# Group normalisation statistics finished for four channel pairs at a time, with a ring of eight loaded pairs

**Profiler page.** The page is one execution under the profiler, slowest core; times in us unless marked ns, Lnnn a source line. Parts: engine busy times, 40 slices in busy tenths (PEclk is TensorE's granted clock), DMA queues, the critical chain, the costliest instruction groups (busy, mean ns, idle before and its releaser), DMA issues.

```text
span 1847.8 us, 25289 instructions
## 1 busy us (share of the span) xinstructions
PE 1696.5 (92%) x8352; PEld 866.1 (47%) x8352; DVE 1362.4 (74%) x1979; ACT 1303.9 (71%) x1814; POOL 1298.9 (70%) x1120
## 2 busy tenths in 40 slices
PE   2989989978886699999999999999999999999998
PEld 1434434444444355455555555555555544444443
DVE  7687777888888999778789999778789844433121
ACT  1578888877777799777778899677778962234442
POOL 1577777767777788887877788787777883335663
PEclk8999999989998899999999999999999999999999
DMA  3122222367762336677753337677732269963432
GB/s 115 35 84 88 94 89 92 109 238 260 267 223 96 98 109 204 239 258 257 247 177 120 116 126 241 232 268 257 247 105 98 98 219 344 347 211 123 128 111 85
DMA packets 225490, 316.58 MB, mean 171 GB/s; under 512 B 17776, under 2 KB 159312, under 8 KB 225360
## 3 DMA queue, kind: packets, MB, share of 16 engines
q1 hardware_dynamic: 225360, 314.96, 50.2%
HBM read 179.77 MB, written 134.74 MB: 170 GB/s over the span
## 4 chain that ended last, share of the span: by engine, by line
PE 69%; DVE 14%; ACT 8%; issue 7%; POOL 2%; DMA 0%; ACTq 0%; SPq 0%; DVEq 0%
PE psum L990 31%; PE psum L935 12%; PE psum L946 12%; PE psum L969 10%; ACT L494 2%; DVE trf L727 2%; DVE pol L750 2%; ACT Z L469 2%; DVE Z L721 1%; PE psum L957 1%; DVE bst L566 1%; ACT sq L483 1%; DVE sq L739 1%; ACT trf L495 1%; PE psum L972 1%
## 5 line engine op out<-in xcount | busy, mean ns | idle before, releaser
L990 PE MATMUL psum<-conv_in,convw 128*128 128x512 f16 x2880 | 644.2, 380 | 9.1 <-DVE outs L773 6.0
L990 PEld LDWEIGHTS psum<-conv_in,convw 128*128 128x128 f16 x2880 | 278.1, 97 | 369.7 <-issue 38.6
L946 PE MATMUL psum<-Grow,split 128*128 128x512 f16 x1536 | 368.2, 391 | 31.9 <-DVE Z L721 24.4
L353 POOL TENSOR_TENSOR conv_in<-x1t,conv_in 128x520 f16<-128x520 f32 x192 | 239.8, 1278 | 82.5 <-ACT conv_in L507 82.5
L969 PE MATMUL psum<-Gcol,Z 128*128 128x254 f16 (+1 forms) x2208 | 277.5, 273 | 3.5 <-issue 3.2
L513 ACT ACTIVATE outs<-psum,gn 128x512 f32<-128x512 f32 x128 | 99.1, 774 | 252.0 <-PE psum L990 185.3
L935 PE MATMUL psum<-arena,mixw 128*128 128x512 f32 x512 | 248.3, 614 | 24.2 <-issue 24.2
L373 POOL TENSOR_TENSOR sq<-sq,pol 128x512 f32<-128x512 f32 x128 | 169.9, 1327 | 142.9 <-ACT sq L490 142.8
L946 PEld LDWEIGHTS psum<-Grow,split 128*128 128x128 f16 x1536 | 152.1, 103 | 217.6 <-issue 58.4
L969 PEld LDWEIGHTS psum<-Gcol,Z 128*128 128x128 f16 x2208 | 214.9, 98 | 68.5 <-issue 36.0
L483 ACT ACTIVATE sq<-trf 128x512 f32<-128x512 f32 x256 | 146.9, 622 | 133.3 <-DVE trf L734 78.3
(11 more groups left out here) (160 smaller groups left out, 2526.7 us busy)
## 6 DMA issues: line engine op xcount, KB each, us to landing
pol_dram<-pol SPq DMA_DIRECT2D x128, 512.0 KB, 2.9
arena<-pol_dram SPq DMA_DIRECT2D x128, 512.0 KB, 5.5
x1t<-x_dram SPq DMA_DIRECT2D x64, 640.0 KB, 4.7
raw<-x SPq DMA_DIRECT2D x64, 512.0 KB, 4.3
arena<-x SPq DMA_DIRECT2D x128, 256.0 KB, 5.3
x_dram<-arena SPq DMA_DIRECT2D x256, 128.0 KB, 2.7
out<-outs SPq DMA_DIRECT2D x256, 128.0 KB, 2.4
Zmid<-Z SPq DMA_DIRECT2D x184, 2.0 KB
```

Source lines behind the costliest of these rows:

```text
L353: ins = G.tensor_tensor(conv_in[:, k % 2, 1, rows], x1t[:, k % 2, rows], conv_in[:, k % 2, 0, rows], ALU.subtract)
L946: ins = T.matmul(psum[:, f, :], split[:, k, xt, f, c, kb, :], Grow[:, gt, kb].rearrange("p i r -> p (i r)"), start=(kb, xt, gt) == terms[0 ...
L990: ins = T.matmul(psum[:, 5 + n, :], convw[:, b % 2, wt, (0, 2, 1)[n], kx, :], conv_in[:, k % 2, xt, blocks, 4 - kx:4 - kx + W], start=(kx, ...
```

**Starting point.**

| stretch, us | PE busy | DVE busy | ACT busy | POOL busy | granted clock |
|---|---|---|---|---|---|
| 90 to 320 (full-table steps) | 209.78 | 179.45 | 195.14 | 170.76 | 0.99 |
| 320 to 540 (first image's mixing) | 190.71 | 189.26 | 169.77 | 156.81 | 0.95 |
| 540 to 750 (first convolution steps in its second half) | 172.61 | 195.22 | 179.99 | 172.03 | 0.92 |
| 750 to 1000 | 247.84 | 199.28 | 188.05 | 194.06 | 0.99 |
| 1000 to 1250 | 242.50 | 223.02 | 211.32 | 203.02 | 0.99 |
| 1250 to 1430 | 176.74 | 152.67 | 141.11 | 138.55 | 1.00 |
| whole span | 1696.5 | 1362.4 | 1303.9 | 1298.9 | 0.972 |

**Reference program.**

```python
def _gn(v, G=16, eps=1e-5):
    g = v.reshape(B_, G, C_ // G, H_, W_)
    m = jnp.mean(g, axis=(2, 3, 4), keepdims=True)
    s = jnp.var(g, axis=(2, 3, 4), keepdims=True)
    return ((g - m) / jnp.sqrt(s + eps)).reshape(v.shape)

# layer 0: a fractional Fourier transform of rows and columns, magnitude and angle, then a 64 -> 32 channel mix
x = x + _L0_conv_ref(_gn(x), L0_conv_alpha, L0_conv_w)
# layer 1: a 5x5 convolution with reflected borders, 32 -> 32 channels
x = x + _L1_conv_ref(_gn(x), L1_conv_weight)
```

**Patch.** The pairs are put into sets: the first four sets have two pairs each, the other fourteen have four, 18 sets in place of 32. A set's aggregates, sums, root and scale are worked out in one go on up to four columns. The factor 0.5 behind the root's refinement is folded into the variance (0.25 ahead of the root), so a round has one link less. The ring holds eight pairs, so loads are issued four channels earlier; statistics from channel 16 on are taken 14 steps ahead in place of ten. The output tile `outs` lies in the memory of `Gfull`, and its first writer waits until the last full-table matmul is done.

```diff
-    RAWS = 6
+    RAWS = 8
-    LINKS1 = 7
+    LINKS1 = 6
+    SMALL = 4
-        outs = sb("outs", [P, 2, 2, W])
+        outs = Gfull[:, :, :, :, :].rearrange("p t k i n -> p (t k i n)").bitcast(F32)[:, 0:4 * W]\
+            .rearrange("p (h j w) -> p h j w", h=2, j=2)
-        bst1 = sb("bst1", [P, 8, 6])
-        mv1 = sb("mv1", [P, 2, 2])
-        gw1 = sb("gw1", [P, 4, 2])
-        gn1 = sb("gn1", [P, 2, 4])
+        bst1 = sb("bst1", [P, 16, 6])
+        mv1 = sb("mv1", [P, 4, 2])
+        gw1 = sb("gw1", [P, 4, 4])
+        gn1 = sb("gn1", [P, 2, 8])
-        def group_at(n, first):
-            s, r = divmod(n - first, 4)
-            return s if r == 0 and 0 <= s < NGROUP else None
+        def set_of(p):
+            return p // 2 if p < 2 * SMALL else p // 4 + SMALL // 2
+        def set_pairs(s):
+            return range(2 * s, 2 * s + 2) if s < SMALL else range(4 * s - 2 * SMALL, 4 * s - 2 * SMALL + 4)
+        def stats_at(n):
+            return [m for m, small in ((n + 10, True), (n + 14, False)) if 8 <= m < NCH and (m < 4 * SMALL) == small]
+        def set_at(n, first):
+            p, r = divmod(n - first, 2)
+            return set_of(p) if r == 0 and 0 <= p < NPAIRS and p == set_pairs(set_of(p))[0] else None
...
-                if n % 2 and 2 * RAWS <= n + 13 < NCH:
-                    load_raw((n + 13) // 2)
+                if n % 2 and 2 * RAWS <= n + 17 < NCH:
+                    load_raw((n + 17) // 2)
...
             def normalise_pair(p):
-                pool.wait_ge(S["link1"], (p // 2 + 1) * LINKS1)
+                pool.wait_ge(S["link1"], (set_of(p) + 1) * LINKS1)
...
             def rows_out(k, h):
                 act.wait_ge(S["cv_mm"], 3 * k + 2 * h + 1)
+                act.wait_ge(S["s2_mm"], WIDE)
...
             def mean1(s):
+                g, mean, var, _, work1 = work_of(s)
                 dve.wait_ge(S["st1_p"], 2 * s + 1)
-                V.tensor_copy(mean, sums1[:, 0:4:2])
-                V.tensor_copy(var, sums1[:, 1:4:2]).then_inc(S["st1_read"], 1)
+                V.tensor_copy(mean, sums1[:, 0:2 * g:2])
+                V.tensor_scalar(var, sums1[:, 1:2 * g:2], 0.25, None, ALU.mult).then_inc(S["st1_read"], 1)
                 dve.wait_ge(S["st1_read"], s + 1)
-                link1(V.tensor_tensor(work1, mv1[:, :, 0], mean, ALU.subtract), s, 1)
-                V.tensor_tensor(work1, work1, work1, ALU.mult).then_inc(S["st1_v"], 1)
+                link1(V.tensor_tensor(work1, mv1[:, 0:g, 0], mean, ALU.subtract), s, 1)
+                V.scalar_tensor_tensor(work1, work1, 0.25, work1, ALU.mult, ALU.mult).then_inc(S["st1_v"], 1)
...
             def scale1(s):
-                k = 2 * (s % 2)
+                g, mean, var, root1, work1 = work_of(s)
+                k = set_pairs(s)[0] % 8
                 dve.wait_ge(S["st1_a"], s + 1)
                 link1(V.reciprocal(work1, root1), s, 2)
                 link1(V.tensor_tensor(work1, work1, var, ALU.mult), s, 3)
                 link1(V.tensor_tensor(work1, work1, root1, ALU.add), s, 4)
-                link1(V.tensor_scalar(work1, work1, 0.5, None, ALU.mult), s, 5)
-                link1(V.reciprocal(gn1[:, 0, k:k + 2], work1), s, 6)
-                V.scalar_tensor_tensor(gn1[:, 1, k:k + 2], mean, -1.0, gn1[:, 0, k:k + 2], ALU.mult, ALU.mult)\
+                link1(V.reciprocal(gn1[:, 0, k:k + g], work1), s, 5)
+                V.scalar_tensor_tensor(gn1[:, 1, k:k + g], mean, -1.0, gn1[:, 0, k:k + g], ALU.mult, ALU.mult)\
                     .then_inc(S["link1"], 1)
...
-                if group_at(n, -3):
-                    scale1(group_at(n, -3))
-                if 8 <= n + 10 < NCH:
-                    channel_stats(n + 10)
+                if set_at(n, -3):
+                    scale1(set_at(n, -3))
+                for m in stats_at(n):
+                    channel_stats(m)
```

More of the change, by code:

```diff
@@ L43, in frft_conv_kernel @@
     NPAIRS = NCH // 2
-    NGROUP = NPAIRS // 2
     NU = H // (2 * Q)
@@ L138, in row_halves @@
             return raw[:, m // 2 % RAWS, m % 2].rearrange("p k (f w) -> p f k w", f=2)
-        def group_at(n, first):
-            s, r = divmod(n - first, 4)
-            return s if r == 0 and 0 <= s < NGROUP else None
+        def set_of(p):
[4 more added lines that the diff above has]
+            return [m for m, small in ((n + 10, True), (n + 14, False)) if 8 <= m < NCH and (m < 4 * SMALL) == small]
+        stats_order = list(range(8)) + [m for n in range(FIRST, NCH) for m in stats_at(n)]
+        def set_at(n, first):
+            p, r = divmod(n - first, 2)
+            return set_of(p) if r == 0 and 0 <= p < NPAIRS and p == set_pairs(set_of(p))[0] else None
         def units_at(n):
@@ L176, in frft_conv_kernel @@
         x1_blocks = x1_dram.rearrange("b (c q) k w -> b c q k w", q=Q)
-        sums1 = psum[:, 4, 0:4]
-        sums1_sq = psum[:, 4, 4:6]
+        sums1 = psum[:, 4, 0:8]
+        sums1_sq = psum[:, 4, 12:16]
         sums2 = psum[:, 4, 8:12]
@@ L335, in normalise_pair @@
             def normalise_pair(p):
-                pool.wait_ge(S["link1"], (p // 2 + 1) * LINKS1)
+                pool.wait_ge(S["link1"], (set_of(p) + 1) * LINKS1)
                 a = raw[:, p % RAWS].rearrange("p c k w -> p (c k w)")
-                G.tensor_scalar(a, a, gn1[:, 0, p % 4:p % 4 + 1], gn1[:, 1, p % 4:p % 4 + 1], ALU.mult, ALU.add)\
+                G.tensor_scalar(a, a, gn1[:, 0, p % 8:p % 8 + 1], gn1[:, 1, p % 8:p % 8 + 1], ALU.mult, ALU.add)\
                     .then_inc(S["norm_done"], 1)
@@ L404, in root_of_variance1 @@
                 act.wait_ge(S["st1_v"], 3 * s + 3)
-                A.activation(gw1[:, 1, :], gw1[:, 0, :], ACT.Sqrt).then_inc(S["st1_a"], 1)
+                g = len(set_pairs(s))
+                A.activation(gw1[:, 1, 0:g], gw1[:, 0, 0:g], ACT.Sqrt).then_inc(S["st1_a"], 1)
             act.wait_ge(S["setup_v"], 1)
@@ L523, in _ @@
                     folded_table_minus()
-                if group_at(n, -3):
-                    root_of_variance1(group_at(n, -3))
+                if set_at(n, -3):
+                    root_of_variance1(set_at(n, -3))
                 if stat2_at(n, 3) is not None:
@@ L565, in channel_stats, with work_of @@
                 dve.wait_ge(S[f"raw_in{p % RAWS}"], loads(p, RAWS))
-                V.bn_stats(bst1[:, m % 8, :], raw[:, p % RAWS, c].rearrange("p k w -> p (k w)")).then_inc(S["st1_bn"], 1)
-            mean, var, root1, work1 = gw1[:, 2, :], gw1[:, 0, :], gw1[:, 1, :], gw1[:, 3, :]
+                V.bn_stats(bst1[:, m % 16, :], raw[:, p % RAWS, c].rearrange("p k w -> p (k w)")).then_inc(S["st1_bn"], 1)
+            def work_of(s):
+                g = len(set_pairs(s))
+                return g, gw1[:, 2, 0:g], gw1[:, 0, 0:g], gw1[:, 1, 0:g], gw1[:, 3, 0:g]
             def spread1(s):
-                dve.wait_ge(S["st1_bn"], 4 * s + 4)
-                for g in range(2):
-                    k = 4 * (s % 2) + 2 * g
+                last = 2 * set_pairs(s)[-1] + 1
+                dve.wait_ge(S["st1_bn"], 1 + max(stats_order.index(m) for m in range(last + 1)))
+                for g, p in enumerate(set_pairs(s)):
+                    k = 2 * p % 16
                     ins = V.bn_aggr(mv1[:, g, :], bst1[:, k:k + 2, :].rearrange("p c s -> p (c s)"))
@@ L577, in mean1 @@
             def mean1(s):
+                g, mean, var, _, work1 = work_of(s)
                 dve.wait_ge(S["st1_p"], 2 * s + 1)
-                V.tensor_copy(mean, sums1[:, 0:4:2])
-                V.tensor_copy(var, sums1[:, 1:4:2]).then_inc(S["st1_read"], 1)
+                V.tensor_copy(mean, sums1[:, 0:2 * g:2])
+                V.tensor_scalar(var, sums1[:, 1:2 * g:2], 0.25, None, ALU.mult).then_inc(S["st1_read"], 1)
                 dve.wait_ge(S["st1_read"], s + 1)
-                link1(V.tensor_tensor(work1, mv1[:, :, 0], mean, ALU.subtract), s, 1)
-                V.tensor_tensor(work1, work1, work1, ALU.mult).then_inc(S["st1_v"], 1)
+                link1(V.tensor_tensor(work1, mv1[:, 0:g, 0], mean, ALU.subtract), s, 1)
+                V.scalar_tensor_tensor(work1, work1, 0.25, work1, ALU.mult, ALU.mult).then_inc(S["st1_v"], 1)
             def var1(s):
+                g, _, var, _, _ = work_of(s)
                 dve.wait_ge(S["st1_p"], 2 * s + 2)
-                ins = V.scalar_tensor_tensor(var, sums1_sq, EPS, var, ALU.add, ALU.add)
+                ins = V.scalar_tensor_tensor(var, sums1_sq[:, 0:g], 0.25 * EPS, var, ALU.add, ALU.add)
                 ins.then_inc(S["st1_v"], 1)
             def scale1(s):
-                k = 2 * (s % 2)
+                g, mean, var, root1, work1 = work_of(s)
+                k = set_pairs(s)[0] % 8
                 dve.wait_ge(S["st1_a"], s + 1)
@@ L838, in _ @@
                     pad_x1(chunk_at(n, 2))
[L839 to L842, removed]
+                if (set_at(n, -5) or 0) > 1:
+                    mean1(set_at(n, -5))
+                if set_at(n, -4):
```

(13 more changed lines are left out.)

**Predicted.** The prediction took the limit to vary by stretch: ScalarE and VectorE alternating, TensorE until rounds hold up VectorE, VectorE around 600 us, then a TensorE with little idle time. 7.5 + 15.2 + 3.1 + 2 - 2.4 = 25.4 us gave 1824 us, range 1808 to 1838.

**Outcome.** New time over old: 0.976, so faster.

The changed kernel takes 1805.62 us (median of 4 runs, 1803.34 to 1807.06) against 1849.69 us; the ratio is 0.976, with a 95% interval of 0.9744 to 0.9777. It is 44 us faster, where 25.4 us were forecast. The profiled execution took 1806.39 us, its span is 1804.6 us.

The account below looks back on a forecast made before the run.

Parts of the forecast that it names:

- the late rounds: From 750 to 1430 us TensorE idles only 13 us, so eight dropped rounds bring hardly more than their TensorE sums, about 2 us.
- the steps around 600 us: VectorE is on the chain for nearly everything; dropping the round whose scale holds it gains 3.1 us, its mean not counted.
- the full-table steps: From 90 to 320 us, ScalarE and VectorE alternate on the chain; three dropped rounds at 2.5 us each gain 7.5 us.
- the first mixing: First image's mixing steps: a round holds up VectorE and the bank the next mix needs; two dropped (steps 41, 49) gain 15.2 us.
- Statistics doubled in four early steps: Steps 2 to 5 carry two statistics each because they start four channels earlier, at 0.60 us: a loss of 2.4 us.
- The way in which it could have ended slower: GpSimd's fold and normalisation, which stay, made the long steps; only doubled statistics' 2.4 us count: 1851.8 us; slower by over 0.2%: 0.04.

**Why the prediction was right in direction and too small.**

The cause of the 44 us. A round of statistics is a chain of small operations, most of them on VectorE, with two sums on TensorE between them, and VectorE is on the chain of waits in many steps. The change makes the rounds fewer and shorter. Dropping 14 of 32 rounds, with each round as long as before, took the kernel to 1814.5 us, against 1850.92 us for the kernel before on the same chip: 36.4 us. Shortening each of the 32 rounds by one operation, with none dropped, took it to 1830.85 us: 20 us. Both together gave 1805.6 us. The ring of eight pairs and the place of the output tile gave nothing beyond the scatter of 2 us: with them, all 32 rounds and the shorter round it was 1830.6 us.

Two terms of the forecast's sum of 25.4 us failed: the shorter round, which stood in it at nothing, and the late rounds, which stood in it at 2 us. A third, for the steps around 600 us, was too small by the mean that it left out. The terms for the full-table steps and for the first mixing were too large for the rounds dropped there, and made up for some of that.

The term that was missing: the shorter round. The change folds a factor of 0.5 into another operation, and the prediction gave that no price and did not say why. It is worth 20 us alone and 8.9 us on top of the dropped rounds. The operation itself took 341 ns in the mean, 10.9 us in 32 rounds. But it also made the last operation of the scale come due, in the full-table steps, 0.13 us after GpSimd had begun an addition of 1.27 us, behind which a 128x2 operation took 1.16 us instead of 0.16 us. One operation less lets it through ahead of GpSimd there; over all 32 rounds the last operation fell from 27.5 to 10.5 us. What would have shown it ahead of time was in the profile before: the same kind of operation on two columns (SCALAR_TENSOR_TENSOR) took 149 ns in the mean in one line, where one of its operands lies in PSUM, and 860 ns in another, where both lie in SBUF, and their size can't explain the difference.

"The remaining eight rounds bring hardly more than their sums on TensorE, about 2 us": this failed too. From step 63 on the change gains 15.1 us. With the eight late rounds put back the kernel took 1813.1 us, 7.5 us more, 7.0 us of it in the steps 85 to 91 and 117 to 123. For the other six rounds the argument held. It was an average over 680 us with 13 us of TensorE idle time, and two short places with another limit were hidden in it: there the second normalisation is worked out by dependent operations on VectorE too, and its sums wait on TensorE for VectorE's reads. With only the dropped rounds' dependent operations put back on VectorE, 3.3 us of the 7.0 us came back in these places, with only their sums and reads 3.5 us. Of the other 7.6 us the shorter rounds gain 5.1 us when nothing else is changed; 2.5 us stay open, about as much as one step there (the 70th) scatters over the eight kernels measured, 14.6 to 17.7 us.

"Around 600 us VectorE is on the chain; the scale holds it 3.1 us, its mean not counted": the mechanism was right, the size was not. Steps 53 to 63 gain 9.1 us, 7.6 us of it with rounds dropped alone. Of these 7.6 us the step with the scale and the one behind it (57 and 58) have 2.7 us, close to the forecast; the steps 54 to 56, in which the mean and the round's sums fall, have 4.6 us: TensorE waited 9.2 us in one go for VectorE to read the round's first sum, before it could write the second normalisation's.

"7.5 us from three rounds in the full-table steps": the stretch gained 7.9 us, which is near by luck. With rounds dropped and their length as before it gained 3.2 us; the shorter rounds alone gain 7.4 us there, and in the change four of the seven rounds of this stretch stay and are shorter. The 2.5 us for a round were misread: the round's mean lies in the two steps that were taken for steps without one (179.41 us in the kernel before, off the chain, as VectorE waits for GpSimd behind it), and 0.5 us of the 2.5 us belong to the step ahead of the scale, where VectorE's angle operation takes 1.20 us in place of 0.68 us. A dropped round frees 2.06 us in its own step, 1 us is taken back in the next two, and 0.4 us comes again in the third: 1.5 us each for the rounds of the steps 17 and 25. The third, in step 33, brings 0.3 us: this step takes 10.95 us in the kernel after as well, as does step 35, which never had a scale. The 1 us is taken back because the angle operation, now earlier, meets a GpSimd multiplication. In the changed kernel's timeline,

```profile
209.10 1.26 POOL L382 TENSOR_TENSOR pol<-trf,sq 128x512 f32<-128x512 f32 x1
...
209.65 1.26 DVE L770 SCALAR_TENSOR_TENSOR pol<-pol,trf 128x512 f32<-128x512 f32 x1
```

the operation takes 1.26 us and ends 0.55 us after GpSimd does; in the same step of the kernel before it began when GpSimd was through and took 0.68 us.

"15.2 us from two rounds in the first mixing": 12.2 us, 11.3 us of it with rounds dropped alone. The mechanism held, somewhat oversized: the two longer steps that were compared hold the scale of one round and the mean of the next, and the scale belongs to a round that stayed.

"Statistics doubled in four early steps cost 2.4 us": they cost about 1 us. Up to step 9 the change loses 1.8 us; with all sets of two pairs, and so no doubled statistics, the changed kernel loses 0.7 us there.

The way in which it could have ended slower, that the long steps were long because of the fold and the normalisation on GpSimd, did not come about: both stay, and the long steps went.

What a round costs. The dropped rounds' dependent operations on VectorE alone (seven in each), read by nobody, brought back 10.9 us; their two sums on TensorE with VectorE's reads alone 10.5 us; all of a round 25 us. So a chain of small operations is paid both as VectorE time, stretched by GpSimd, and as meetings of two engines that each work in order. That the two prices add up is not shown.

**What to carry to other kernels.**

Count small dependent operations by the longest time that each takes in the trace, not by their size, and look at what runs on GpSimd at that moment; one link more or less can decide on which side of a GpSimd operation the next one falls. Before an idle time is called too small for a gain, cut the stretch by what limits it: two short places with their own chain can hold nearly all that a change brings there (7.0 of 7.5 us here). Where two engines that work in order pass a small sum back and forth through a bank that others use, batching saves the meetings as well as the operations.

**What the runs showed of the hardware.**

A VectorE operation with two operands in SBUF can be held up by a GpSimd operation until that has ended, however small it is: 128x2 in 1.16 us, ending 0.02 us after GpSimd, where it took 0.16 us when it began 0.05 us ahead of GpSimd. The Trainium skill's page "SBUF — State Buffer" (section "Who interferes with whom") says that a VectorE instruction with two SBUF inputs contends with a GpSimd instruction that reads SBUF, and that issue order decides who blocks. The trace agrees for VectorE, in both orders; that GpSimd is held up where VectorE begins first is not seen here (its addition took 1.27 us either way).

Of the operations with one operand in these rounds, the reciprocals were never held up, though some began behind a running GpSimd operation (at 428.44 us, 0.17 us), and the product with a constant was. Duration min/median/max in ns, kernel before:

```profile
L593 DVE RECIPROCAL gw<-gw x32: 147/153/165, 37.3 to 1413.3; 128x2 f32<-128x2 f32 x32
L597 DVE RECIPROCAL gn<-gw x32: 165/165/167, 38.0 to 1414.1; 128x2 f32<-128x2 f32 x32
L596 DVE TENSOR_SCALAR gw<-gw x32: 168/170/1089, 37.8 to 1413.9; 128x2 f32<-128x2 f32 x32
```

The longest of the products began at 652.60 us, 0.09 us behind a GpSimd operation, and ended 0.02 us after it. The same section of the Trainium skill's page "SBUF — State Buffer" lists `tensor_scalar` among the operations that can take the shared ports when their operands meet certain conditions; the trace agrees for this product.
